# Attention with an exact two-pass softmax: the copy of a head's output at another place in ScalarE's order

### What does this kernel compute?

```python
scores = jnp.einsum('bqhd,bkhd->bhqk', Q, K) * scale
scores = scores + _alibi_bias(S, H, x.dtype)[None]
attn = jax.nn.softmax(scores, axis=-1)
out = jnp.einsum('bhqk,bkhd->bqhd', attn, V).reshape(B, S, D)
x = _layernorm(x + (out @ Wo + bo))
x = _layernorm(x + _ffn(x, U1, V1, b1, U2, V2, b2))
```

### What was edited?

Once per head, from the second head on, ScalarE copies the output of the head before. The call stood behind the exponential of block b = 5 (`LAG * NB - 3`, with `LAG` 2 and `NB` 4), the second of the tile; it now stands ahead of the wait and the exponential of block b = 4 (`(LAG - 1) * NB`), the first of the tile. The copy itself and its two waits are the same.

```diff
                         for i, j in enumerate(ORDER):
                             b = t * NB + i
+                            if b == (LAG - 1) * NB and not (isinstance(base, int) and base + k == 0):
+                                copy_out(base, k - 1)
                             act.wait_ge(block_made, (base + k) * BLOCKS + (b + 1))
                             nc.scalar.activation(probs[:, t % PR, j * N:(j + 1) * N], scores2[(b + par) % XB][:, :],
                                                  ACT.Exp).then_inc(exp_done, 1)
-                            if b == LAG * NB - 3 and not (isinstance(base, int) and base + k == 0):
-                                copy_out(base, k - 1)
```

### What did one profiled run look like?

One profiled execution on the slowest core, in us unless ns is written; L12 is line 12 of the kernel. 1 busy time (PEld: TensorE's weight loads), 2 busy tenths in 40 slices (PEclk: granted clock), 3 DMA queues, 4 the chain that ended last, 5 costly groups with the idle time before them and its releaser, 6 DMA issues. The chain is left out here.

```text
span 3075.3 us, 67855 instructions
## 1 busy us (share of the span) xinstructions
PE 2915.2 (95%) x26944; PEld 1024.0 (33%) x26944; DVE 2759.7 (90%) x2836; ACT 2471.7 (80%) x4552; POOL 221.8 (7%) x392
## 2 busy tenths in 40 slices
PE   9937999999999999999999999999999999998897
PEld 5622222222222222222222222222222222224665
DVE  7839999999999999999999999999999999983776
ACT  4423889998988898999889999889889988996443
POOL 3000000000000000000000000000000000002453
PEclk9977999999999999999999999999999999999999
DMA  7644222222222222222222222222222222224442
GB/s 245 247 168 141 68 76 77 78 76 77 78 78 75 76 75 80 79 80 79 79 79 77 78 77 75 77 77 78 76 78 78 77 77 76 76 74 142 126 124 62
DMA packets 144181, 285.69 MB, mean 93 GB/s; under 512 B 26096, under 2 KB 65904, under 8 KB 143760
## 3 DMA queue, kind: packets, MB, share of 16 engines
q1 hardware_dynamic: 143888, 281.60, 29.6%
HBM read 213.10 MB, written 69.21 MB: 92 GB/s over the span
## 5 line engine op out<-in xcount | busy, mean ns | idle before, releaser
L674 DVE TENSOR_REDUCE b_chunk_max<-pair 128x1 f32<-128x1024 f32 x2048 | 2412.9, 1220 | 163.2 <-PE pair L511 140.9
L639 ACT ACTIVATE b_probs<-pair 128x512 f32<-128x512 f32 x4096 | 2230.9, 598 | 262.5 <-PE pair L541 55.6
L564 PE MATMUL pair<-b_probs,b_v 128*32 128x512 f32 x8192 | 1060.7, 593 | 44.9 <-ACT b_out L622 44.7
L511 PE MATMUL pair<-b_k,b_q 54*128 54x512 bf16 x4096 | 791.8, 383 | 62.7 <-DVEq L678 44.5
L541 PE MATMUL pair<-b_q,b_k 105*32 105x512 bf16 x8192 | 811.7, 385 | 2.9 <-ACT b_probs L639 1.1
L511 PEld LDWEIGHTS pair<-b_k,b_q 54*128 54x128 bf16 x4096 | 197.0, 93 | 820.6 <-issue 593.5
L541 PEld LDWEIGHTS pair<-b_q,b_k 105*32 105x32 bf16 x8192 | 215.8, 93 | 744.3 <-ACT b_probs L639 699.8
L551 PE MATMUL pair<-b_qa,b_ka 51*128 51x512 bf16 x2048 | 390.5, 378 | 3.8 <-ACT b_probs L639 3.5
L554 PE MATMUL pair<-b_qb,b_kb 54*128 54x512 bf16 x2048 | 389.4, 377 | 0.0
L564 PEld LDWEIGHTS pair<-b_probs,b_v 128*32 128x32 f32 x8192 | 248.5, 109 | 149.5 <-ACT b_probs L639 62.9
L695 POOL TENSOR_TENSOR b_neg_parts<-b_neg_max,b_zeros 128x16 bf16<-128x16 f32 x64 | 14.1, 220 | 2439.6 <-DVE b_neg_max L666 2439.6
(11 more groups left out here) (70 smaller groups left out, 1062.8 us busy)
## 6 DMA issues: line engine op xcount, KB each, us to landing
b_ka<-k_parts SPq DMA_DIRECT2D x128, 204.0 KB
b_k<-k_parts SPq DMA_DIRECT2D x192, 128.0 KB
v_rows<-a_v SPq DMA_DIRECT2D x4, 4096.0 KB, 18.8
b_q<-q_parts SPq DMA_DIRECT2D x128, 128.0 KB
b_kb<-k_parts SPq DMA_DIRECT2D x128, 128.0 KB
b_v<-v_rows SPq DMA_DIRECT2D x64, 256.0 KB
out_raw<-b_out SPq DMA_DIRECT2D x64, 256.0 KB, 2.0
b_k<-k_parts SPq DMA_DIRECT2D x64, 204.0 KB
```

What stands on the lines that cost most here:

```text
L511: last = nc.tensor.matmul(scores1[c % 2][:, i * N:(i + 1) * N], q1[par][a:a + R1, t * P:(t + 1) * P], k1[par][a:a + R1, keys + i * N:keys ...
L564: last = nc.tensor.matmul(out_ps[32 * j:32 * j + VW, :], v2[par][:, t, :], probs[:, t % PR, j * N:(j + 1) * N], start=(t == 0), stop=(t == ...
L639: nc.scalar.activation(probs[:, t % PR, j * N:(j + 1) * N], scores2[(b + par) % XB][:, :], ACT.Exp).then_inc(exp_done, 1)
L674: nc.vector.tensor_reduce(chunk_max[par][:, c:c + 1], scores1[c % 2][:, :], AX.X, ALU.max).then_inc(chunk_read, 1)
```

### How long did it take before?

| what | value |
| --- | --- |
| median time | 3079.74 us |
| the profiled execution's own time | 3077.08 us |
| its span in the trace | 3075.3 us |
| TensorE (PE) busy | 2915.2 us, 95% |
| VectorE (DVE) busy | 2759.7 us, 90% |
| ScalarE (ACT) busy | 2471.7 us, 80% |
| exponentials, line 639 | 4096, 598 ns each, 262.5 us idle ahead of them |
| chunk maxima, line 674 | 2048, 1220 ns each, 163.2 us idle ahead of them |

### What did the forecast say?

ScalarE, at 0.593 us per exponential, was taken to bound the middle of the program. Of at most 0.46 us per head (29 us over 63 heads), 0.41 us was taken, 26 us less: 3054 us, range 3046 to 3068.

### Did it help?

Faster: a run takes 1.6% less time than it did.

The kernel takes 3029.62 us (median of 4 runs, 3028.99 to 3033.33) against 3078.96 us before: a ratio of 0.984, 95% interval 0.9823 to 0.9857, or 49.3 us less. The forecast was 3054 us, with 3046 to 3068 as its range.

A forecast was written before the change was run, and what follows sets the result against it.

The forecast's parts named there:

- the copy would find its data ready when called earlier: At a head's boundary, the last value product ends at 1426.44 and the moved copy starts about 1426.76: 0.32 us to spare.
- TensorE would lose less ahead of the block that reuses the bank than it gains ahead of the value product: At the boundary, the value product comes at 1428.07 instead of 1428.67; exponential 8 could follow at 1429.46, before ScalarE's 1429.60.
- the cap: ScalarE, gapless at 0.593 us per exponential, limits the gain to its boundary idle time: at most 0.46 us per head, 29 us.
- to give it room: VectorE's 163.2 us of idle time in all leave room for more than the change asks.
- The feared mutual wait: If the last value product came 0.7 us later, ScalarE and TensorE block each other: 0.24 us lost per head, 3095 us; slower 0.05.

### Why was the prediction right in direction and wrong in size?

Blocks and their exponentials are counted within a head, four to a key tile, so exponentials 4 and 8 are the first of tile 1 and of tile 2, the head's second and third; a round is the time from the value product of one key tile to that of the next. The main cause: TensorE's stream of instructions set the pace of the attention, and the change took a wait of 0.88 us per head out of it for a new one of 0.14. Before, the first value product of a head started 1.10 us behind the block ahead of it, where 0.22 is usual, because it waited for the copy; after, it starts 0.23 us behind it. In exchange that block, which reuses the bank of exponential 4, now starts 0.45 us instead of 0.31 behind the chunk ahead of it, since the copy delays this exponential. The round from value product to value product fell from 3.262 to 2.519 us, the next by 0.032 us, and 0.775 us in 63 heads are 48.8 us of the measured 49.3.

- That the copy would find its data ready when called earlier was right: it starts 0.12 us behind the recorded end of the product that it needs, where 0.32 were forecast, and ScalarE runs on into it without an idle piece. After the change the first value product starts at its usual distance behind the block ahead of it, where the recorded wait for the copy was 44.7 us in 63 heads.
- That TensorE would lose less ahead of the block that reuses the bank than it gains ahead of the value product was right. The product was put at 2.66 us after the last one of the old head; it came at 2.52, and the old kernel had 3.26. It came sooner because the copy began 1.15 us behind the start of that last product and not the forecast 1.35: the working went back from the old place by two exponentials, but the copy also takes up the idle time ahead of exponential 4, which before the change started at 1.36.
- The step that failed is the cap. The prediction read 48 exponentials in 28.47 us without a gap as ScalarE's limit, 0.593 us each, and so let ScalarE come out of the boundary no sooner than 0.46 us earlier, and took 0.41 us for the gain per head. That row is not without idle time: ScalarE is busy for 26.07 of the 28.47 us, as the timeline joins instructions across short idle pieces, here of 0.08 to 0.13 us, two in each tile. After the change four exponentials behind the copy started 0.48 us apart, and ScalarE took the 0.48 us of the copy back within a tile or so. The 0.593 us is a quarter of TensorE's round of 2.38 us: ScalarE was being fed at that rate. The first exponential of tile 2 started 3.88 us after the old head's last value product, 4.65 before: 0.77 us earlier and not 0.46. With the forecast 2.66 us for TensorE and no cap the sum would have been 0.60 us per head, 38 us, 3041 us by the old median.
- Two runs show that the cap was no limit. With the copy left out altogether, 0.48 us less for ScalarE in each head, the heads took 8.2 us less than with the change, which is the 0.14 us that TensorE's round still had over the others, and not 30 us. With a 128x128 copy more in each of the 1024 key tiles, 0.19 us each and 195 us in all, the heads took 9.6 us more, and the tiles away from the boundary kept their 2.38 us.
- VectorE was no limit either, though it idled less than ScalarE: with its maxima cut by a quarter, 543 us off their busy time, the heads of the one execution traced took 1.6 us more than with the change. The prediction was right to give it room.
- The feared mutual wait did not come. What exists of it is the 0.14 us; with the copy one exponential later, behind exponential 4, that wait is gone, but the value product waits 0.20 us for the copy again, and the heads take 9.4 us more. So the new place is the better of these two.

The Trainium skill, in "Perfetto Trace Analysis", section "Identifying the Most-Contended Engine", names the engine with the highest occupancy as the one to work on and takes occupancy as a fair measure for the vector and scalar engines (TensorE it judges by other measures). Here the runs disagree: VectorE, 91% busy over the span, could lose a quarter of its work and ScalarE could take on 1024 copies with next to no effect on the tiles. The same page's section "Optimization Strategy" says to find what each gap of the limiting engine waits for; the trace agrees, as TensorE's gap with its releaser, 44.7 us, pointed at the right place and nearly at the right size.

One more rival is that the round of 2.38 us is itself held by ScalarE, as a tile's last block reuses the bank of the tile's first exponential. The traces speak against it. In a usual tile that block starts 0.195 us behind the recorded end of that exponential, but in tile 1 after the change, where it does wait, 0.053 us behind (means of 60 heads): some 0.14 us are to spare. With the copy left out, exponential 4 started 0.06 us sooner behind its block than the first exponential of a usual tile, and the tile's last block came no sooner, 0.31 us behind the chunk as everywhere. Not settled: what TensorE's 2.38 us are made of. No run gave TensorE less to do, so that its own work sets the round is inferred from the runs on the other two engines.

### What carries over to other kernels?

A timeline row that joins many instructions doesn't show that its engine is full: read the busy time of that stretch, look for a place where the engine has fallen behind, and see how close the instructions stand while it catches up. Where three engines run in step, price a wait on the engine whose order holds it, from start to start, and check the others by giving them more or less to do. A copy out of a bank that the next accumulation waits for should stand in its engine's order where its data just arrives, even ahead of work that other engines need soon, as long as that engine can catch up; of the three places measured here, that one was the fastest.

### What did the runs show of the hardware?

ScalarE's records overlap: an exponential of 128x512 from PSUM is recorded with 598 ns, yet such instructions start 0.48 us apart when it is behind (four in 2.07 us, the last of them 0.63 us long). In a usual tile they start 0.68, 0.49, 0.48 and 0.73 us apart: two of the records overlap the one ahead, and two stand 0.08 to 0.13 us behind it. So a pace of 0.593 us, close to the recorded 598 ns, only looks full. The 128x128 copies are recorded with 289 ns and held ScalarE for 0.19.

The Trainium skill, in "Perfetto Trace Analysis", section "Optimizing Scalar/DVE Operations", says that a profiled instruction's latency holds more than the time its engine is taken, as the second half of its overhead overlaps with the next instruction. The trace agrees: 598 ns recorded, 0.48 us between starts.

TensorE's recorded idle time of 0.71 us for the wait was less than its cost of 0.88, because the value products usually start 0.18 us before the recorded end of the block ahead of them.

The phase ahead of the heads is not the same in every execution: the first value product started at 283.3 us in the kernel with the short maxima and at 299.7 us in the one with the copy behind exponential 4, both on one chip, with nothing changed in that phase. Differences of this size between single executions say nothing of the change.
